# Products in array quarters, batched transfers of x and softmax transposes ahead of T in a per-domain attention kernel

## The edit

T's two products with block-diagonal weights (128 by 128, over 250 columns) become four with the plain 64 by 64 matrices, one for each quarter of the array. The second operands of the quarters that cross from one half of the partitions to the other come from a new copy, `xsw`, with the two halves swapped. The values become two products per pair, each of one half's 64 rows, that write 50 rows at partitions 0 and 64. The softmax tile gets a pitch of 64, so that its transposes give 114 rows. `xbd` and `xsw` are loaded for 2, 2 and 1 chunks at a time, four transfers each; the reordering of x from `xin` to `xint` goes from ScalarE to two transfers. The transposes of x come in three lumps and one bank instead of two and two. On TensorE, the softmax transposes move to the head of a step, T right behind them, then attention product, scores, values, transposes back and residual; on ScalarE, the eviction of those transposes comes first and the exponential comes behind the evictions of the values.

```diff
+X_LOADS = [(0, 2), (2, 4), (4, 5)]
+X_LOAD_OF = [0, 0, 1, 1, 2]
-XT_LUMPS = [(0, 5), (5, 5)]
+XT_LUMPS = [(0, 4), (4, 3), (7, 3)]
...
 @block.sync
+            def load_x(t, g):
+                lo, hi = X_LOADS[g]
+                p0 = chunk(t, lo) % (U * ITS * 2) * PC
+                for s in range(2):
+                    mine, other = slice(s * E, (s + 1) * E), slice((1 - s) * E, (2 - s) * E)
+                    px = bass.ds(p0, (hi - lo) * PC)
+                    sp.dma_start(xbd[mine, lo:hi, :, s, :].rearrange("p u q j -> p (u q) j"), xt[mine, px, :]
+                                 ).then_inc(xb_in[g], 16)
+                    sp.dma_start(xsw[mine, lo:hi, :, :].rearrange("p u q j -> p (u q) j"), xt[other, px, :]
+                                 ).then_inc(xb_in[g], 16)
...
                         ge(sp, S["t_mm"], c - 4)
                         d = sp.value_load(gdom[0:1, bass.ds(c, 1)], min_val=0, max_val=D - 1)
-                        sp.dma_start(a_sb[:, u, :, :, :].rearrange("p h s e -> p (h s e)"),
-                                     a_tab[:, bass.ds(d, 1), :, :, :].rearrange("p a h s e -> p (a h s e)")
+                        sp.dma_start(a_sb[:, u, :, :].rearrange("p h e -> p (h e)"),
+                                     a_tab[:, bass.ds(d, 1), :, :].rearrange("p a h e -> p (a h e)")
                                      ).then_inc(a_in[u], 16)
-                        if u == 0 and "xt_on" in on:
-                            sp.wait_ge(S["xt_ev"], t * 2)
-                        ge(sp, S["s_mm"], c - 4)
-                        ge(sp, S["v_mm"], c - 4)
+                    if "xt" in on and u == 0:
+                        sp.wait_ge(S["x_in"], (t + 1) * 32)
+                        sp.sem_inc(S["sp_go"], 1)
+                        ge(sp, S["xt_mm"], t * 3)
                         for s in range(2):
-                            r = slice(s * E, (s + 1) * E)
-                            sp.dma_start(xbd[r, u, :, s, :], xt[r, pairs(c), :]).then_inc(xbd_in[u], 16)
+                            sp.dma_start(xint[0:NP, :, s, :], xin[0:NP, s, :, :]).then_inc(S["xc_in"], 16)
...
+                    if "front" in on and u == 1:
+                        ge(sp, S["v_mm"], (t - 5) * U - 1)
+                        load_x(t, 1)
+                    if "front" in on and u == 2:
+                        ge(sp, S["v_mm"], (t - 5) * U)
+                        load_x(t, 2)
+                    if "ahead" in on and u == 4:
+                        sp.wait_ge(S["xt_ev"], (t + 1) // ITS * (ITS * 3))
+                        sp.sem_inc(S["sp_go"], 1)
+                        if "front" in on:
+                            sp.wait_ge(S["v_mm"], (t - 5) * U + 2)
+                        load_x(t + 1, 0)
...
 @block.gpsimd
-                    if u == 2 and "x" in on:
-                        pool.wait_ge(S["xc_done"], t + 1)
+                    if u == 1 and "x" in on:
+                        pool.wait_ge(S["xc_in"], (t + 1) * 32)
                         x_list(t + 1)
-                    if u == 3 and "x" in on:
+                    if u == 2 and "x" in on:
                         gather_x(t + 1)
...
 @block.scalar
+                    if lagged(on, u, 3):
+                        c, b = chunk(t, u, 3), BUF3[(u - 3) % U]
+                        act.wait_ge(S["pt_mm"], c + 1)
+                        ge(act, S["av_mm"], c - AGO3[(u - 3) % U] + 1)
+                        nc.scalar.activation(pt_sb[0:ROWS, b, :], ps_pt[0:ROWS, 0:W], ACT.Copy
+                                             ).then_inc(S["pt_ev"], 1)
                     if "front" in on:
...
-                    if "xt" in on and u == 1:
-                        act.wait_ge(S["x_in"], (t + 1) * 32)
-                        ge(act, S["xt_mm"], t * 2)
-                        nc.scalar.activation(xint[0:NP, :, :, :].rearrange("p f s e -> p s f e"), xin[0:NP, :, :, :],
-                                             ACT.Copy).then_inc(S["xc_done"], 1)
...
+                    if "xt" in on and u == 3:
+                        x_out(t, 0, on)
+                    if "xt" in on and u == 4:
+                        x_out(t, 2, on)
+                    if "xt" in on and u == 3:
+                        x_out(t, 1, on)
                     if lagged(on, u, 1):
                         c, b = chunk(t, u, 1), (u - 1) % U
-                        act.wait_ge(S["sub_done"], c + 1)
-                        nc.scalar.activation(e_sb[0:TOK, b, :], e_sb[0:TOK, b, :], ACT.Exp).then_inc(S["e_exp"], 1)
                         act.wait_ge(S["v_mm"], c + 1)
                         ge(act, S["av_mm"], c - 4)
                         for s in range(2):
+                            r = slice(s * E, s * E + F)
                             last = nc.scalar.activation(
-                                vbd[0:TOK, b, :, :, s, :],
-                                ps_v[0:TOK, 0:PC * E].rearrange("p (q h d) -> p q h d", q=PC, h=H),
-                                ACT.Copy, scale=vmask[0:TOK, s:s + 1])
+                                vbd[r, b, :, :, s, :],
+                                ps_v[r, 0:PC * E].rearrange("p (q h d) -> p q h d", q=PC, h=H), ACT.Copy)
                         last.then_inc(S["v_ev"], 1)
+                        act.wait_ge(S["sub_done"], c + 1)
+                        nc.scalar.activation(e_sb[0:TOK, b, :, 0:F], e_sb[0:TOK, b, :, 0:F], ACT.Exp
+                                             ).then_inc(S["e_exp"], 1)
...
 @block.tensor
                     if "front" in on:
                         c = chunk(t, u)
-                        if u == 0 and "xt_on" in on:
-                            pe.wait_ge(S["xt_ev"], t * 2)
                         pe.wait_ge(a_in[u], (t - 4) * 16)
+                        pe.wait_ge(xb_in[X_LOAD_OF[u]], (t - 4) * 64)
                         ge(pe, S["t_ev"], c)
-                        for h in range(H):
-                            last = nc.tensor.matmul(ps_t[:, h * HW_:(h + 1) * HW_],
-                                                    a_sb[:, u, h, :, :].rearrange("p s e -> p (s e)"),
-                                                    xt[:, pairs(c), :].rearrange("p q f -> p (q f)"),
+                    if lagged(on, u, 3):
+                        c, b = chunk(t, u, 3), (u - 3) % U
+                        pe.wait_ge(S["e_norm"], c + 1)
+                        ge(pe, S["pt_ev"], c)
+                        e = e_sb[0:TOK, b, :, :].rearrange("p g j -> p (g j)")
+                        for q in range(PC):
+                            last = nc.tensor.transpose(
+                                ps_pt[0:ROWS, q * TOK:(q + 1) * TOK], e[:, q * 2 * E:q * 2 * E + ROWS],
+                                ident[0:TOK, 0:TOK])
+                        last.then_inc(S["pt_mm"], 1)
+                    if "front" in on:
+                        for r, e in ((0, 0), (1, 1), (0, 1), (1, 0)):
+                            k = slice(r * E, (r + 1) * E)
+                            xs = xbd[k, u, :, e, :] if r == e else xsw[k, u, :, :]
+                            last = nc.tensor.matmul(ps_t2[e * E:(e + 1) * E, r, 0:HW_], a_sb[k, u, r ^ e, :], xs,
                                                     start=True, stop=True)
                         last.then_inc(S["t_mm"], 1)
...
+                        for q in range(PC):
+                            for s in range(2):
+                                k = slice(s * E, (s + 1) * E)
+                                last = nc.tensor.matmul(ps_v[s * E:s * E + F, q * E:(q + 1) * E],
+                                                        xbd[k, b, q, s, :], wv[k, :], start=True, stop=True)
+                        last.then_inc(S["v_mm"], 1)
...
-                        for q in range(PC):
-                            last = nc.tensor.matmul(ps_v[0:TOK, q * E:(q + 1) * E],
-                                                    xbd[:, b, q, :, :].rearrange("p s j -> p (s j)"), wv[:, :],
-                                                    start=True, stop=True)
-                        last.then_inc(S["v_mm"], 1)
```

More of the change, by code:

```diff
@@ L41 @@
 TOK = 2 * F
+ROWS = E + F
 W = PC * TOK
@@ L104, in sem @@
             return ctx.enter_context(nc.semaphore(name))
-        ps_t, ps_s, ps_pt, ps_v, ps_y, ps_bk = (
+        ps_s, ps_pt, ps_v, ps_y, ps_bk, ps_xt = (
             ctx.enter_context(nc.psum_tensor(n, [P, 512], F32))
-            for n in ("ps_t", "ps_s", "ps_pt", "ps_v", "ps_y", "ps_bk"))
-        ps_xt = ctx.enter_context(nc.psum_tensor("ps_xt", [P, 2, 512], F32))
-        a_banks = [(ps_xt[:, 0, :], ps_xt[:, 1, :]), (ps_y, ps_bk)]
+            for n in ("ps_s", "ps_pt", "ps_v", "ps_y", "ps_bk", "ps_xt"))
+        ps_t2 = ctx.enter_context(nc.psum_tensor("ps_t2", [P, 2, 512], F32))
+        ps_t = ps_t2[:, 0, :]
+        a_banks = [(ps_t2[:, 1, :], ps_xt), (ps_y, ps_bk)]
         ident = sb("ident", [P, P])
@@ L116, in build @@
         wv = sb("wv", [P, E])
```

(143 more changed lines are left out.)

11 lines of the change are left out of this document (4 added, 7 removed).

## What the kernel has to compute

```python
B, F, E, H, D = 16384, 50, 64, 2, 8     # HD = E // H = 32
idx = domain_ids - 1
k = (x @ W_key).reshape(b, f, H, HD)
v = (x @ W_Value).reshape(b, f, H, HD)
q = einsum('bfe,beo->bfo', x, W_Query_domains[idx]).reshape(b, f, H, HD)
scores = einsum('bihd,bjhd->bhij', q, k) / sqrt(HD)
out = einsum('bhij,bjhd->bihd', softmax(scores), v).reshape(b, f, E)
out = relu(out + x @ W_Res)
out = (out - mean(out)) * rsqrt(var(out) + EPS) * ln_scale[idx] + ln_bias[idx]
```

## Where the time went without the edit

| what | value |
|---|---|
| median of three runs | 8415.51 us (8414.46 to 8424.28) |
| profiled execution, its own time | 8423.83 us |
| its span | 8421.7 us |
| TensorE busy | 8107.8 us, 96% |
| VectorE / ScalarE / GpSimd busy | 6155.1 / 6153.4 / 6049.8 us, 73% / 73% / 72% |
| mean granted TensorE clock, share of full | 0.989 |
| DMA queue of SyncE / of GpSimd, share of 16 engines | 29.8% / 18.0% |
| T waiting for the copied selection, whole span | 138.1 us |
| one round, T of chunk 1 to T of the next round's chunk 1 | 4100.41 to 4125.12 us, 24.71 us |
| issue of a selection copy on SyncE; its median time to landing | 0.53 us; 2.1 us |

### One profiled run, no edit

How to read it: one execution, slowest core, us unless ns; L and a number is a source line. 1 busy time by engine, 2 the same in 40 slices (tenths; PEclk the granted TensorE clock), 3 DMA queues, 4 the chain that set the end, 5 groups by cost and what they waited for, 6 DMA issues and landing times.

```text
span 8421.7 us, 288439 instructions
## 1 busy us (share of the span) xinstructions
PE 8107.8 (96%) x91083; PEld 7204.0 (86%) x91083; DVE 6155.1 (73%) x10882; ACT 6153.4 (73%) x12245; POOL 6049.8 (72%) x6948
## 2 busy tenths in 40 slices
PE   6999999999999999999999999999999999999995
PEld 4888888888888888888888888888888888888884
DVE  5677777777777777777777777777777777777775
ACT  2777777777777777777777777777777777777773
POOL 1577777777777777777777777777777777777776
PEclk8999999999999999999999999999999999999997
DMA  1444444444444445444444444444444444444442
GB/s 46 109 132 134 132 133 132 134 132 135 131 135 130 134 132 135 131 134 132 133 133 132 133 132 132 132 133 132 134 131 134 132 134 132 133 132 134 132 126 78
DMA packets 1899855, 1080.88 MB, mean 128 GB/s; under 512 B 1600560, under 2 KB 1811896, under 8 KB 1899827
## 3 DMA queue, kind: packets, MB, share of 16 engines
q1 hardware_dynamic: 1783667, 639.34, 29.8%
q0 software_dynamic: 116160, 441.18, 18.0%
HBM read 238.21 MB, written 216.28 MB: 54 GB/s over the span
## 4 chain that ended last, share of the span: by engine, by line
PE 68%; DMA 12%; SPq 11%; issue 4%; ACT 3%; DVE 1%; POOL 1%; ACTq 0%; POOLq 0%; DVEq 0%
PE ps_t L731 15%; PE ps_s L773 12%; PE ps_y L742 11%; DMA a_sb<-a_tab 11%; PE ps_v L790 10%; PE ps_y L797 6%; PE ps_xt L754 5%; PE ps_pt L783 5%; SPq L275 5%; PE ps_bk L764 3%; SPq L282 3%; ACT xt L651 3%; SPq L264 2%; PE ps_y L695 0%; ACTq L651 0%
## 5 line engine op out<-in xcount | busy, mean ns | idle before, releaser
L356 POOL TENSOR_TENSOR e_sb<-e_sb,sm 100x500 f32<-100x500 f32 x1650 | 1850.2, 1121 | 1251.7 <-DVE sm L552 1243.4
L564 DVE TENSOR_REDUCE mx<-ps_s 100x10 f32<-100x500 f32 x1650 | 1115.2, 676 | 1538.4 <-PE ps_s L773 1426.0
L731 PE MATMUL ps_t<-xt,a_sb 128*128 (+1 forms) x6600 | 1695.2, 379 | 139.0 <-DMA a_sb<-a_tab 138.1
L773 PE MATMUL ps_s<-xbd,t_sb 128*100 128x100 f32 x16500 | 1777.9, 255 | 0.0
L790 PE MATMUL ps_v<-wv,xbd 128*100 128x64 f32 x16500 | 1678.8, 249 | 0.0
L773 PEld LDWEIGHTS ps_s<-xbd,t_sb 128*100 128x100 f32 x16500 | 1604.7, 168 | 37.6
L671 ACT ACTIVATE e_sb<-e_sb 100x500 f32<-100x500 f32 x1650 | 1022.6, 620 | 818.4 <-DVE e_sb L569 774.2
L790 PEld LDWEIGHTS ps_v<-wv,xbd 128*100 128x100 f32 x16500 | 1587.0, 168 | 0.0
L658 ACT ACTIVATE pt_sb<-ps_pt 100x500 f32<-100x500 f32 x1650 | 968.5, 587 | 818.7 <-PE ps_pt L783 735.1
L731 PEld LDWEIGHTS ps_t<-xt,a_sb 128*128 128x128 f32 x6600 | 1228.7, 190 | 387.6 <-issue 256.0
L742 PEld LDWEIGHTS ps_y<-pt_sb,vbd 100*64 100x64 f32 x33000 | 1095.5, 137 | 531.0 <-issue 529.8
(11 more groups left out here) (105 smaller groups left out, 9317.9 us busy)
## 6 DMA issues: line engine op xcount, KB each, us to landing
a_sb<-a_tab SPq DMA_DIRECT2D x1650, 128.0 KB, 2.1
xbd<-xt SPq DMA_DIRECT2D x3300, 62.5 KB, 2.2
yst<-yt SPq DMA_DIRECT2D x330, 625.0 KB, 4.0
xin<-in_x,x_idx POOLq DMA_INDIRECT x660, 3.9
out_y<-o_sb,o_idx POOLq DMA_INDIRECT x660
gb_sb<-gb_scratch,g_idx POOLq DMA_INDIRECT x330, 3.8
xt<-in_w_q SPq DMA_DIRECT2D x1, 128.0 KB, 3.0
g_tab<-gdom_scratch SPq DMA_DIRECT2D x5, 6.4 KB
```

What stands on the lines that cost most here:

```text
L356: nc.gpsimd.tensor_tensor(v, v, r, ALU.mult).then_inc(S["e_norm"], 1)
L564: nc.vector.tensor_reduce(out=mx[0:TOK, b, :], in_=sv, axis=AX_X, op=ALU.max).then_inc(S["max_done"], 1)
L731: last = nc.tensor.matmul(ps_t[:, h * HW_:(h + 1) * HW_], a_sb[:, u, h, :, :].rearrange("p s e -> p (s e)"), xt[:, pairs(c), :].rearrange( ...
L773: last = nc.tensor.matmul(ps_s[0:TOK, q * TOK:(q + 1) * TOK], t_sb[:, BUF3[b], q, :, :].rearrange("p h i -> p (h i)"), xbd[:, b, q, :, :]. ...
```

## On the chip

Change in run time: +28.5%.

The changed kernel takes 10821.3 us (median of four runs, 10806.83 to 10825.73) against 8419.9 us for the kernel before: 1.285 times as long, 95% interval 1.283 to 1.287. The profiled execution has a span of 10815.9 us, and its mean granted clock is 0.864 in place of 0.989.

The account below looks back on a forecast made before the run. TensorE's products, busy 96%, were taken to set the 24.7 us round. T's 2.3 and the values' 0.65 us less, transposes' 0.3 more gave 22.05; waits of 0.8 and 0.2 made 23.05, about 7850 us, range 7480 to 8200.

Parts of the forecast that it names:

- The copy of x off ScalarE was not on the path.: ScalarE's reordering copy of x: taking it off was said to be off the path, with no time in the sum.
- If all four quarters overlap, T falls to about 0.47 us: T on TensorE: four overlapping quarter products cut it from 0.93 to about 0.47 us, 2.3 us less per round.
- the prediction had 0.3: Softmax transposes on TensorE: carrying 114 instead of 100 columns adds 0.3 us to a round.
- 4 us every five rounds: First chunk of a ring block: T waits for four transfers and the selection, 4 us, 0.8 us per round.
- Of the 4.2 us between normalization and transposes little is left.: Softmax transposes 2.5 us earlier, exponential behind the values: little of the 4.2 us left, so 0.2 us per round added.
- The way in which it was to end slower: TensorE's array: only two quarters run at a time, T stays at 0.93 us, about 8640 us; chance of slower 0.10.

## Review

### Why the prediction was wrong

The forecast was 7850 us, faster; the kernel took 10821.3 us in place of 8419.9. The main cause: the two transfers that took over the reordering of x from ScalarE go over 125 partitions, use about 5 of the 16 DMA engines, and hold up what is queued behind them on SyncE, the back transfer and then the selection (the copy of the domain's weights) that TensorE waits for. With these transfers over 128 partitions, and nothing else changed, the kernel took 8729.8 us instead of 10821.3; with the copy back on ScalarE 8697.1 us. The wide transfers win back 2091.5 of the 2401 us lost. While the narrow transfers were in flight the DMA engines were 0.33 to 0.40 busy (5 of 16 are 0.31) at 77 to 91 GB/s; over 128 partitions 1.24 at 282 GB/s. Each narrow transfer ends with five packets of 4 bytes in the trace, each wide one with 16, which fits 5 and 16 engines; which of the engines they were, no view here shows. The Trainium skill, "DMA: Bandwidth & Descriptors", section "Why a DMA increments its semaphore by 16 and not by 1", states that a transfer is split over the largest number of engines up to 16 that divides the size of its slowest dimension on both sides; 125 gives 5 and 128 gives 16. The two sizes tried here agree.

**"The copy of x off ScalarE was not on the path."** This is the step that failed. The copy itself was not; its replacement was. The prediction looked at what left ScalarE and put at nothing what came onto SyncE's queue: 640,000 bytes a round at a third of the engines' width. Behind them the back transfer landed after 7.3 instead of 4.0 us, and in each round TensorE waited 3.9 us or more for the selection of chunk 1. The kernel before with these two transfers in place of the copy, and nothing else changed, took 12397.9 us (one run) instead of 8421.

**The clock, which had no term.** After each wait of 3.9 us the next step ran at a granted clock of 0.53 and took 7.0 us. With 3.4 us of useless transposes put into the wait, the clock stayed at 1.00, the step took 4.3 us and the kernel 9984.3 us (one run). The step began no sooner for it (useless work and the rest of the wait took 4.1 to 5.0 us together), so the 837 us that came back, of the 2091.5, were the slow clock and not the wait. The kernel before waited 0.4 us once a round and kept 1.00 in its steady stretches. The Trainium skill, "TensorE: Matmul & The Clock Gate", section "Why this matters for your kernels", advises against idle gaps between bursts of matmuls, since they bring the slower clock back; this trace agrees, with 0.53 granted behind a wait of 3.9 us.

**"If all four quarters overlap, T falls to about 0.47 us", 2.65 us less per round in all.** T is the first product of a step, now in quarters of the array. The overlap was right, the size was not. T fell from 0.93 to 0.58 us and the values from 0.85 to 0.69, but the scores between them, untouched in shape and without a term in the sum, rose from 0.88 or 0.96 to 1.06 us, and the softmax transposes from 0.43 or 0.44 to 0.53, some 0.5 us per round where the prediction had 0.3. A round in which TensorE is kept fed is 24.1 us long (with the wide transfers), not 22.05, so it gains 0.6 us over the kernel before and not 2.65. A wait of 0.43 us for an eviction of x between its three lumps, which now share one bank, was not foreseen either. The Trainium skill, "TensorEngine Tiling (Array Packing)", section "Key Properties", says that changing the tiling mode drains TensorE; the new steps go between quarters and the whole array, and the scores' growth agrees with that, but no run took it apart.

**"4 us every five rounds" at a ring block's first chunk.** There, once in five rounds, T needs four transfers of x and the selection, all issued behind the last eviction of x. The mechanism was right and the size too small. The wait is 5.1 to 5.3 us: between the last transfer of x and the issue of the selection 1.45 us pass on SyncE (5023.75 to 5025.20 with the wide transfers), which had no term. And the step behind the wait runs at half clock (granted 0.50), for 7.3 us in place of about 4. With the wide transfers the round with the block's start takes 31.95 us (two rounds from 5002.77 to 5058.82 us, less one of 24.1), 7.85 more than the others. Per round that is 1.6 us and takes more than the 0.6 us gained: (4 x 24.1 + 31.95) / 5 = 25.7 us against 24.7, about the 3.7% that stay lost. That rests on the timeline; no run took these 3.7% apart.

**"Of the 4.2 us between normalization and transposes little is left."** The transposes came earlier in the step and the exponential later. Right: 1.2 us were left. No wait came of it, so the 0.2 us per round added for it were not needed.

**The way in which it was to end slower**, that only two quarters of the array run at a time and T stays at 0.93 us, did not happen. The time ended slower for a reason that the forecast had not named.

My first theory after the result, that the issue of many small pieces held SyncE's queue, fell too. With selections and x ahead of these transfers the kernel took 11020.6 us, and with pieces of 2560 instead of 256 bytes, whose issue took 1.6 instead of 3.9 us, 10845.0 us. The long issues were a side effect that needed both, few engines and small pieces: over 125 partitions with pieces of 2560 bytes the two issue in 1.6 us and the back transfer behind them in 0.71, over 128 partitions with pieces of 256 bytes in 1.5 and 0.63.

### What to carry to other kernels

Before moving an on-chip copy from an engine to DMA, look at its partition count: 125 partitions cost 2091.5 us here that 128 did not, and the sign is a low DMA share while transfers wait in line. Price the replacement on the queue that gets it, with what stands behind it, not only the engine that is relieved. A wait of some 4 us on TensorE costs more than itself: 837 us of this loss were the clock, and useless work in the gap bought them back.

### What was not expected of the hardware

- A narrow transfer of many small pieces lengthens the issue of the next, full-width one: the back transfer `yst` took 3.09 us to issue behind `xint` over 125 partitions with pieces of 256 bytes, 0.71 with pieces of 2560 bytes, and 0.63 us behind `xint` over 128. Behind the small pieces it moved its first packet at 5014.54 us, 3.8 us after the start of its issue, when the pieces of `xint` ran out.
- The scores, the same ten instructions, cost 0.88 to 0.96 us before and 1.06 us where quarter-array products follow them.
- Over 128 partitions the two transfers land 3.4 us after their issue (median); over 125 they took 9.2 us from the first issue to the last packet (5006.17 to 5015.4 us), and 11.0 us in the other order of the queue, where TensorE waited for them.
